# Attention denominators turned by transfers instead of VectorE, and maxima products issued behind the third score

## The chip, the cores and the metric

The kernel runs on one core of one Trainium2 chip. The metric is the device time of one execution in microseconds. Before the change the median of three runs is 3466.58 us (3465.72 to 3470.15). The execution that the profiler recorded took 3470.18 us, with a span of 3468.5 us from the first instruction to the last; all rows below are of that one.

## The reference

A two-layer block over x of 8 batches x 512 rows x 256 and a context of 8 x 1601 x 256: cross attention with 16 heads of 16, a top-1 expert layer, a second cross attention with one wide head, and a product-key memory layer. The change lies in the first one alone:

```python
v = (values @ Wv.T).reshape(N, -1, H, Dh)
k = (keys @ Wk.T).reshape(N, -1, H, Dh)
q = (query @ Wq.T).reshape(N, -1, H, Dh)
energy = jnp.einsum('nqhd,nkhd->nhqk', q, k)
attn = jax.nn.softmax(energy / jnp.sqrt(jnp.float32(EMBED_DIM)), axis=3)
out = jnp.einsum('nhql,nlhd->nqhd', attn, v).reshape(N, -1, H * Dh)
```

## The kernel before

The program is a row of stages, one block after the other: `project` writes queries, keys and values to DRAM, `attend_heads` (tiles named `at_...`, about 290 to 1450 us of the span) computes the 16-head attention, and then come the experts, the wide attention and the memory layer. Only `attend_heads` is touched.

**Units and steps.** Its work is cut into 32 units: 8 batches x 4 groups of 4 heads. A unit has 1601 keys in 13 tiles of up to 128 (the last has 65), so 52 score tiles of 128 keys x 512 queries. TensorE (PE) runs a unit as 13 steps, `for kt in range(1, KT + 1)`. In step kt it issues the four scores of key tile kt (L552, one per head j; heads 0 and 2 use the upper half of the array's rows, heads 1 and 3 the lower, so that two run side by side), two "maxima" pairs (L528), and the four value products of key tile kt-1 (L560). Step 13 takes the next unit's tile 0 as its scores. The constant `BETWEEN` says before which of the four scores the maxima pairs stand: before, 2.

**Scores to exponentials.** A score lands in one of three PSUM banks (`SBANKS`). ScalarE (ACT) takes the exponential of each (L635) into an SBUF ring, and a score waits until the exponential of the score three earlier has freed its bank: the third score of a step (s2) waits for the last exponential of the step before (exp3), the fourth (s3) for the first exponential of its own step (exp0).

**Maxima.** Softmax needs each row's maximum before the scores, as an extra operand row. So the scores are computed once more ahead of time, in 26 jobs per unit (`max_jobs`), each a pair of products into one of two PSUM banks (`MBANKS`), which VectorE (DVE) reduces (L698). Job n of a unit waits for the reduction of job n-2. Jobs 8 to 25 of unit u+1 run in steps 1 to 9 of unit u, two per step; jobs 0 to 7 of unit u+2 in steps 10 to 13. In step `TURN_AT` = 10, PE also transposes the maxima of the next unit (L538), into the bank that would be the next score's, ACT copies them out (L651), GpSimd (POOL) splits them in two parts (`split`, L748 and L749), and SyncE (SP) sends those parts into the operand tile (`rows_out`, L439). In that step the scores behind the transposition wait for one exponential more, since it has taken a bank: its third score for its own step's exp0.

**Denominators.** The value products carry columns of ones, so the accumulator of a unit holds head j's 16 outputs in rows 32j to 32j+15 and its denominators in rows 32j+16 and on. ACT copies it to `acc` (L644, `sums_out`) at the end of the unit. Then `invert` runs on DVE in three pieces, ahead of jobs 14, 16 and 18 of the maxima that DVE is reducing (`INVERT_AT`): a 32x32-block transposition of `acc` (L678) that turns the denominators into columns, a reciprocal of 128x16 numbers (L680), and a transposition of their broadcast back to rows (L682) into `den`. POOL multiplies `acc` by `den` (L757, `divide`), and SP sends the four heads to DRAM (`heads_out`, L446).

**The queue of SP.** SP issues all loads of the stage. For each of the first 28 units, as soon as the unit's products are through: `load`, twelve transfers of the keys and queries of four units on (L398, L400) and one of the values of two units on (L430); then `rows_out` for the unit two on; then `heads_out`. The last four units have no `load`. POOL's own order is `spread` (values, L737), `divide` of unit u, `split` of unit u+2, then transfers of zeros to DRAM (`clear`).

Of the kernel before, what the change touches and what calls it, by code (L numbers as in the profile page):

```python
# [13 lines left out]
F32 = mybir.dt.float32  # L14
# [9 lines left out]
P = 128  # L24
B, S, D = 8, 512, 256
# [5 lines left out]
H, DH = 16, 16  # L31
HG = 4
G = H // HG
# [27 lines left out]
def gate(eng, sem):  # L61


    eng.sem_inc(sem, 1)
# [255 lines left out]
def attend_heads(nc, sem, t):  # L320
# [14 lines left out]
    SCALE = 1.0 / float(D) ** 0.5  # L335
    UNITS = B * G
    NLOAD = 2 * 2 * len(Q_PART)
    INVERT_IN, INVERT_AT = 3, (14, 16, 18)
    TURN_AT = 10
    BETWEEN = 2  # L340
    NJ = len(max_jobs)
    PER_STEP = NJ // KT
    assert NJ == PER_STEP * KT and QT * REST <= MSPAN
# [18 lines left out]
    with Stage(nc, "at") as st:  # L362
# [5 lines left out]
        pmax, nmax = st.sb("pmax", [P, 2, HG // 2, QT, NM]), st.sb("nmax", [P, HG * QT])  # L368
        mfull, mpart = st.sb("mfull", [HG * QT, P]), st.sb("mpart", [HG * QT, 2, P], F32R)
        acc, den, o = (t["quad"][:, i, :] for i in (0, 2, 3))  # L370
        accT = t["quad"][:, 1, :].rearrange("p (b r) -> p b r", r=32)
        inv = st.sb("inv", [P, S // 32])
        bo = st.sb("bo", [P, D])
        bo_in, biased, m_copied, own_split = sem("at_bo"), sem("at_biased"), sem("at_max_copied"), sem("at_own_split")
        ps_s, ps_m, ps_o = st.ps("pss", [P, SBANKS, 512]), st.ps("psm", [P, MBANKS, 2, 512]), st.ps("pso", [P, 512])
# [9 lines left out]
        def turned_at(u):  # L385
            return ps_s[0:HG * QT, turn_slot(u), 0:P]

        own, acc_out, o_ready, o_stored, ones, inverted = (
            sem(f"at_{n}") for n in ("own", "acc_out", "o_ready", "o_stored", "ones", "inverted"))
# [25 lines left out]
        with nc.Block() as block:  # L415
            @block.sync
            def _(sp):
                def load(b, g, used=True):
                    u, v_slot = b * G + g, g % 2
                    if used:  # L420

                        sp.wait_ge(pv, (u + 1 - SLOTS) * NST + PRING)
                        for n in range(len(Q_PART)):
                            for h in range(2):
                                heads_in(sp, b, g, n, h)
                    else:
                        first_heads_in(sp, g, (0, 1) if g else (0,))

                    sp.wait_ge(v_dense_used, u + 1)
                    sp.dma_start(vd[:, v_slot, :, :].rearrange("p a c -> p (a c)"), t["v_dram"][b, g]).then_inc(v_in[v_slot], 16)  # L430

                def rows_out(b, g):

                    u = b * G + g
                    sp.wait_ge(m_parts, u + 2)
                    for h in range(2):
                        for part in range(2):
                            row = h * HALF + TERMS + part
                            sp.dma_start(qs[row:row + 1, g, :, :].rearrange("a p (q n) -> a (p q) n", n=P).bitcast(F32),  # L439
                                         mpart[h * MROWS:(h + 1) * MROWS, part, :].bitcast(F32)).then_inc(m_in, 16)  # L440

                def heads_out(b, g):

                    sp.wait_ge(o_ready, b * G + g + 2)
                    for j in range(HG):
                        sp.dma_start(t["o_dram"][b, (g * HG + j) * DH:(g * HG + j + 1) * DH],  # L446
                                     o[j * 32:j * 32 + DH, :]).then_inc(o_stored, 16)

                sp.sem_inc(m_in, 1)
                sp.sem_inc(o_stored, 1)  # L450
                for g in range(2):
                    load(0, g, False)
                rows_out(0, 0)
                load(0, 2, False)
                sp.dma_start(bo[:, :], t["bo_in"]).then_inc(bo_in, 16)
                load(0, G - 1, False)
                rows_out(0, 1)

                with sp.Fori(0, B - 1) as b:
                    for g in range(G):  # L460
                        load(b + 1, g)
                        rows_out(*((b, g + 2) if g + 2 < G else (b + 1, g + 2 - G)))
                        heads_out(b, g)
                sp.wait_ge(k_out, len(halves))
                for n, tile in t["route"].items():
                    sp.dma_start(tile.ap(), t[n + "_in"]).then_inc(t["route_in"], 16)

                sp.wait_ge(o_stored, 1 + G * HG * 16)
                sp.dma_start(t["heads0"], t["o_dram"][0].rearrange("(k p) n -> p k n", p=P)).then_inc(t["heads_in"][0], 16)
                for g in range(G):  # L470
                    if g + 2 < G:
                        rows_out(B - 1, g + 2)
                    heads_out(B - 1, g)
                sp.wait_ge(o_stored, 1 + UNITS * HG * 16)

            @block.tensor
            def _(pe):
# [92 lines left out]
                def unit(b, g):  # L570
# [12 lines left out]
                    for kt in range(1, KT + 1):  # L583
# [3 lines left out]
                        for j in range(HG):  # L587
                            if j == BETWEEN:
                                maxima(kt)
# [71 lines left out]
            @block.vector  # L661
            def _(dve):
                dve.sem_inc(m_red, MBANKS)
                for n, name in enumerate("qkv"):
                    dve.wait_ge(mixed, n + 1)
                    nc.vector.tensor_tensor(full[name][:, :, :], ps_m[:, n % 2, :, 0:D], t["wgt"][name], ALU.add).then_inc(mixed_out, 1)
                for n, dst in enumerate((t["amat"], t["cmat"])):
                    dve.wait_ge(mixed, n + 4)
                    nc.vector.tensor_copy(dst[:, :, :], ps_m[:, (n + 3) % 2, :, 0:D]).then_inc(mixed_out, 1)

                def invert(u, me, piece):

                    if piece == 0:
                        dve.wait_ge(acc_out, u + 2)

                        dve.wait_ge(o_ready, u + 1)
                        gate(dve, t["dve_gate"])
                        me.then(nc.vector.transpose(accT[:, :, :].rearrange("p b r -> p (b r)"), acc[:, :]))  # L678
                    elif piece == 1:
                        me.then(nc.vector.reciprocal(inv[:, :], accT[:, :, DH]))  # L680
                    else:
                        nc.vector.transpose(den[:, :], inv[:, :].unsqueeze(2).broadcast_to([P, S // 32, 32])).then_inc(inverted, 1)  # L682

                def maxima(u, me=None, behind=None):

                    for n, (p, q, c) in enumerate(max_jobs):
                        if behind is not None and n in INVERT_AT:
                            invert(behind, me, INVERT_AT.index(n))
                        if n == 0:

                            dve.wait_ge(m_all, u)
                        dve.wait_ge(m_mm, u * NJ + n + 1)
                        heads, found = pmax[:, :, p, :, :], ps_m[:, n % MBANKS, :, :]
                        if q is None:
                            heads, found = heads[:, :, :, c], found[:, :, 0:QT * REST].rearrange("p j (q n) -> p j q n", n=REST)
                        else:
                            heads = heads[:, :, q, c:c + 1]
                        nc.vector.tensor_reduce(heads, found, AX.X, ALU.max).then_inc(m_red, 1)  # L698
                    dve.wait_ge(m_red, (u + 1) * NJ + MBANKS)

                    dve.wait_ge(m_turned, u)

                    nc.vector.tensor_reduce(nmax[:, :], pmax[:, :, :, :, :].rearrange("p j a q c -> p (j a q) c"), AX.X, ALU.max, negate=True).then_inc(m_all, 1)


                OWN = 2
                maxima(0)
                maxima(1)
                for u in range(1, UNITS - 1):
                    maxima(u + 1, Own(dve, own, u - 1, OWN), u - 1)  # L710
                me = Own(dve, own, UNITS - 2, OWN)
                for u in range(UNITS - 2, UNITS):
                    for piece in range(INVERT_IN):
                        invert(u, me, piece)

            @block.gpsimd
            def _(pool):
# [32 lines left out]

                def divide(u):

                    pool.wait_ge(inverted, u + 1)

                    pool.wait_ge(o_stored, u * 16 * HG + 1)
                    gate(pool, t["pool_gate"])
                    nc.gpsimd.tensor_tensor(o[:, :], acc[:, :], den[:, :], ALU.mult).then_inc(o_ready, 1)  # L757
# [35 lines left out]
                for u in range(UNITS - 2, UNITS):  # L793
                    divide(u)
# [1339 lines left out]
def build(nc, ins, out, debug=None):  # L2134

    with ExitStack() as ctx:
        def sem(name):
            return ctx.enter_context(nc.semaphore(name))
# [20 lines left out]
        quad = stage_life.enter_context(nc.sbuf_tensor("quad", [P, 4, S], F32))  # L2159
# [27 lines left out]
            "v_dram": nc.dram_tensor("v_dram", (B, G, P, KT * HG * DH), F32, kind="Internal").ap(),  # L2187
            "xs_dram": xs_dram, "xs_rows": xs_dram.rearrange("e n d -> (e n) d"), "slots": slots,
            "ys_dram": ys_dram, "ys_rows": ys_dram.rearrange("e n d -> (e n) d"),
            "o_dram": nc.dram_tensor("o_dram", (B, D, S), F32, kind="Internal").ap(),  # L2190
        }
        for n in ("wq", "wk", "wv", "wo", "wr", "l1_q", "l1_k", "l1_v", "l1_oT"):
# [85 lines left out]
```

## Time and profile before

| | us |
|---|---|
| median of 3 runs | 3466.58 (3465.72 to 3470.15) |
| profiled execution | 3470.18 |
| its span | 3468.5 |
| PE busy | 3307.5 (95%) |
| DVE busy | 2446.8 (71%) |
| ACT busy | 1545.6 (45%) |
| POOL busy | 440.0 (13%) |
| maxima reductions (DVE, L698, 832 of them) | 941.7 |
| exponentials (ACT, L635, 1664 of them) | 879.7 |

The busy shares of the whole span are averages over unlike stages. What the change touches is read from the rows of the attention stage. In a row of the timeline the columns are start and duration in us, engine, line, operation, tiles and how many instructions were merged (x2), and in brackets the idle time before it with what ended it. PEld is PE's loading of weights; SPq is an issue of a transfer by SP.

### The profile page before, as it was taken

The numbers are of one execution on the slowest core, as the hardware profiler recorded it, in microseconds if no ns is written. First come the engines' busy times: TensorE is split into PE (matmuls) and PEld (weight loads), VectorE is DVE, ScalarE is ACT, GpSimd is POOL, SyncE is SP. The second block draws the span as 40 slices with busy tenths as digits, with TensorE's granted clock in tenths as the row PEclk, the third lists the DMA queues.
The fourth block names the chain that finished last, engine by engine and source line by source line (L and its number), as shares of the span: only waits on it lengthen the run. The fifth ranks groups of instructions, "written<-read, shape, count | busy, mean of one in ns | idle before, by whom it ended". The sixth has DMA issues, their size and how long they took to land. (4 is left out here: it accounts for less than half of the span.)

```text
span 3468.5 us, 60381 instructions
## 1 busy us (share of the span) xinstructions
PE 3307.5 (95%) x21500; PEld 2115.7 (61%) x21500; DVE 2446.8 (71%) x5435; ACT 1545.6 (45%) x2800; POOL 440.0 (13%) x478
## 2 busy tenths in 40 slices
PE   9988999999999999769979999969999999999999
PEld 5654333333333333358864445448889898888988
DVE  3347888888888888150016565568888888888886
ACT  3324877777788777412214343322222222222221
POOL 0022111111111100030003342300000000000000
PEclk9987999999999999679989999989999999999999
DMA  8784455454545441142111232130000000000000
GB/s 311 284 263 65 79 90 85 84 90 81 89 85 89 73 66 25 35 170 93 36 57 52 69 102 73 44 130 10 11 12 11 12 9 12 11 11 12 11 12 8
DMA packets 118247, 247.90 MB, mean 71 GB/s; under 512 B 17448, under 2 KB 71568, under 8 KB 117584
## 3 DMA queue, kind: packets, MB, share of 16 engines
q1 hardware_dynamic: 102896, 209.48, 25.7%
q0 software_dynamic: 10288, 31.21, 2.7%
q10 hardware_dynamic: 4912, 5.27, 0.5%
q8 instruction: 86, 1.41, 0.2%
q14 instruction: 65, 0.53, 0.1%
HBM read 153.07 MB, written 92.29 MB: 71 GB/s over the span
## 5 line engine op out<-in xcount | busy, mean ns | idle before, releaser
L698 DVE TENSOR_REDUCE at_pmax<-at_psm 128x2 f32<-128x1024 f32 (+1 forms) x832 | 941.7, 1179 | 153.0 <-PE at_psm L528 148.1
L635 ACT ACTIVATE ring<-at_pss 128x512 f32<-128x512 f32 (+1 forms) x1664 | 879.7, 599 | 244.8 <-PE at_pss L552 239.7
L552 PE MATMUL at_pss<-at_qs,at_ks 50*128 50x512 f32 (+1 forms) x1664 | 525.8, 480 | 20.0 <-ACT ring L635 8.4
L552 PEld LDWEIGHTS at_pss<-at_qs,at_ks 50*128 50x128 f32 (+1 forms) x1664 | 230.2, 185 | 495.2 <-ACT ring L635 437.3
L1864 PE MATMUL mt_psd<-mt_xl,mt_key_in 128*128 128x128 f32 x4096 | 490.2, 278 | 2.6 <-DMA mt_key_out<-m_out 2.6
L1864 PEld LDWEIGHTS mt_psd<-mt_xl,mt_key_in 128*128 128x128 f32 x4096 | 468.8, 193 | 4.0 <-DMA mt_key_out<-m_out 2.8
L560 PE MATMUL at_pso<-ring,at_vw 128*32 128x512 f32 (+1 forms) x3328 | 461.9, 628 | 0.0
L1890 PE MATMUL mt_psu<-mt_key_out,mt_g 128*128 128x256 f32 x2048 | 447.4, 379 | 1.3 <-DVE mt_g L2102 1.3
L1890 PEld LDWEIGHTS mt_psu<-mt_key_out,mt_g 128*128 128x128 f32 x2048 | 386.8, 190 | 52.5 <-DVE mt_g L2102 1.4
L528 PE MATMUL at_psm<-at_ks,at_qs 48*128 48x512 f32 (+1 forms) x2048 | 352.0, 404 | 25.3 <-DVE at_pmax L698 18.8
L1952 ACT ACTIVATE mt_g<-mt_psd 128x512 f32<-128x512 f32 x256 | 152.7, 597 | 350.8 <-PE mt_psd L1864 350.5
L528 PEld LDWEIGHTS at_psm<-at_ks,at_qs 48*128 48x128 f32 x2048 | 188.7, 193 | 136.9 <-DVE at_pmax L698 125.0
L2102 DVE TENSOR_TENSOR mt_g<-mt_psc,mt_g 128x512 f32<-128x512 f32 x256 | 164.3, 685 | 55.4 <-PE mt_psc L1879 54.8
L1928 ACT ACTIVATE mt_sims<-mt_psx 128x512 f32<-128x512 f32 x64 | 38.2, 597 | 344.1 <-PE mt_psx L1837 344.1
L1340 PE MATMUL aw_pss<-aw_gT,wide_ctxT 128*128 128x512 f32 (+1 forms) x416 | 184.3, 593 | 1.9 <-ACT aw_gT L1458 1.1
L1879 PEld LDWEIGHTS mt_psc<-mt_hot_w,mt_hot_m 128*128 128x128 f16 x4096 | 136.9, 98 | 36.1 <-issue 34.7
L1176 ACT ACTIVATE ex_hid<-ex_psh,ex_b 128x256 f32<-128x256 f32 x136 | 62.5, 473 | 204.0 <-PE ex_psh L1141 203.7
L2072 DVE TENSOR_TENSOR mt_hot_m<-mt_iota_m,mt_picksT 128x2048 f16<-128x2048 f16 x128 | 150.5, 1219 | 0.0
L1803 POOL DMA_DIRECT2D mt_xl<-xT_dram x32 | 18.5, 578 | 1006.4 <-PE mt_psd L1864 966.9
L1198 DVE COPY ex_xsT<-ex_pst 128x512 f32<-128x512 f32 x17 | 11.8, 692 | 188.8 <-PE ex_psh L1141 188.8
L1837 PE MATMUL mt_psx<-mk,mt_xb 128*128 128x512 f32 x256 | 127.6, 623 | 17.9 <-POOL mt_xb L1812 12.2
L2084 DVE TENSOR_TENSOR mt_hot_w<-mt_hot_y,mt_picksT 128x4096 f16<-128x4096 f16 x64 | 143.8, 2288 | 1.1
(232 smaller groups left out, 3816.9 us busy)
## 6 DMA issues: line engine op xcount, KB each, us to landing
at_ks<-k_dram SPq DMA_DIRECT2D x189, 200.1 KB, 7.0
k_dram<-pj_kp SPq DMA_DIRECT2D x16, 1601.0 KB, 8.3
xs_dram<-at_qf POOLq DMA_DIRECT2D x68, 256.0 KB, 2.9
v_dram<-pj_v SPq DMA_DIRECT2D x8, 1664.0 KB, 6.7
at_vd<-v_dram SPq DMA_DIRECT2D x32, 416.0 KB, 10.3
wide_ctxT<-ctxT SPq DMA_DIRECT2D x8, 1601.0 KB, 7.2
at_qs<-q_dram SPq DMA_DIRECT2D x189, 64.0 KB, 7.3
pj_ctx<-ctxT SPq DMA_DIRECT2D x7, 1601.0 KB, 10.9
```

The lines of the kernel that those rows point to most:

```text
L528: ins = nc.tensor.matmul(ps_m[:, n % MBANKS, h, to:to + w], qs[rows, g, p, q * P:q * P + P], ks[rows, g, p, a:a + w], start=True, stop=True)
L552: nc.tensor.matmul(ps_s[0:r, score_slot(u, n), :], ks[rows, g, j // 2, kt * P:kt * P + r], qs[rows, g, j // 2, :], start=True, stop=True). ...
L560: nc.tensor.matmul(ps_o[j * 32:(j + 1) * 32, :], vw[0:r, g % 2, kt * HG + j, :], pr[0:r, (NST * g + n) % PRING, :], start=kt == 0, stop=kt ...
L635: nc.scalar.activation(pr[0:r, (NST * g + n) % PRING, :], ps_s[0:r, score_slot(u, n), :], ACT.Exp, scale=SCALE).then_inc(expd, 1)
L698: nc.vector.tensor_reduce(heads, found, AX.X, ALU.max).then_inc(m_red, 1)
L1340: ins = nc.tensor.matmul(ps_s[0:r, slot(b, kt), :], ctxT[:, b % 2, k, kt * P:kt * P + r], gT[:, b % 2, k, :], start=k == 0, stop=k == KC - 1)
L1864: ins = nc.tensor.matmul(ps_d[:, j % 2, y * P:y * P + P], key_in[:, k, j * YB + y, :], xl[:, s, k, :], start=k == 0, stop=k == KC - 1)
L1890: ins = nc.tensor.matmul(ps_u[:, 0:D], g[:, off % 2, y, :], key_out[:, y, :], start=y == 0, stop=y == YH - 1)
L1952: nc.scalar.activation(g[:, off % 2, j * YB:(j + 1) * YB, :], ps_d[:, j % 2, :].rearrange("p (y n) -> p y n", n=P), ACT.Gelu).then_inc(g_o ...
L2072: return nc.vector.tensor_tensor(dst.rearrange("p n (m r) -> p n m r", r=RUN), iota[:, 0:cols].rearrange("p (m r) -> p m r", r=RUN).unsque ...
L2084: nc.vector.tensor_tensor(hot_w[:, off % 2, v, :, :].rearrange("p n (m r) -> p n m r", r=RUN), hot_y[:, :, :].rearrange("p n (m r) -> p n ...
L2102: nc.vector.tensor_tensor(gv, ps_c[:, tb % CRING, h, :].rearrange("p (n u y) -> p y u n", u=2, y=YH), gv, ALU.mult).then_inc(w_out, 1)
```

## The change

Three edits, all in `attend_heads`:

- `BETWEEN` goes from 2 to 3, so the two maxima pairs stand behind the third score of a step.
- DVE's two transpositions go. `sums_away` on SP waits for the accumulator's copy, sends the four denominator rows to a DRAM buffer, waits for that, and loads the buffer as 128x16 into `sums`. DVE takes the reciprocal of `sums` into `inv`, in one piece ahead of job 18, behind a wait for that load.
- `inverses_back` on SP waits for the reciprocal, sends `inv` to DRAM, waits, and loads each head's row, broadcast over 16 partitions, into `den` (four transfers). `divide` on POOL waits for those four. In SP's order both functions stand between `load` and `rows_out`.

```diff
-    INVERT_IN, INVERT_AT = 3, (14, 16, 18)
+    INVERT_AT = 18
-    BETWEEN = 2
+    BETWEEN = 3
...
+                def sums_away(b, g):
+                    u = b * G + g
+                    sp.wait_ge(acc_out, u + 2)
+                    sp.dma_start(t["sums_dram"][0], acc[DH:P:32, :]).then_inc(sums_moved, 16)
+                    sp.wait_ge(sums_moved, u * 32 + 16)
+                    sp.dma_start(sums[:, :], t["sums_dram"][0].rearrange("j (s n) -> (j s) n", n=S // 32)).then_inc(sums_in, 16)
+                def inverses_back(b, g):
+                    u = b * G + g
+                    sp.wait_ge(inverted, u + 1)
+                    sp.dma_start(t["sums_dram"][1].rearrange("j (s n) -> (j s) n", n=S // 32), inv[:, :]).then_inc(sums_moved, 16)
+                    sp.wait_ge(sums_moved, u * 32 + 32)
+                    sp.wait_ge(o_ready, u + 1)
+                    for j in range(HG):
+                        sp.dma_start(den[j * 32:j * 32 + DH, :],
+                                     t["sums_dram"][1, j:j + 1, :].broadcast_to([DH, S])).then_inc(inv_spread, 16)
...
                         load(b + 1, g)
+                        sums_away(b, g)
+                        inverses_back(b, g)
                         rows_out(*((b, g + 2) if g + 2 < G else (b + 1, g + 2 - G)))
                         heads_out(b, g)
...
-                def invert(u, me, piece):
...
+                def invert(u):
+                    dve.wait_ge(sums_in, 16 * (u + 1))
+                    nc.vector.reciprocal(inv[:, :], sums[:, :]).then_inc(inverted, 1)
...
                 def divide(u):
-                    pool.wait_ge(inverted, u + 1)
+                    pool.wait_ge(inv_spread, 64 * (u + 1))
```

How the instructions move, at three places. First SP, in one unit of the loop, from the last load to the first store of heads; before:

```order
L430 DMA at_vd<-v_dram 128x832
L435 ISA
L439 DMA at_qs<-at_mpart 1x8x128 x4
L444 REGISTER_ALU
L446 ISA
L446 DMA o_dram<-quad 16x512
```

And now (`sums_dram` is the new buffer):

```order
L430 DMA at_vd<-v_dram 128x832
L445 ISA
L446 DMA sums_dram<-quad 4x512
L447 ISA
L448 DMA at_sums<-sums_dram 128x16
L453 REGISTER_ALU
L454 DMA sums_dram<-at_inv 128x16
L455 REGISTER_ALU
L459 DMA quad<-sums_dram 16x512 x4
L435 REGISTER_ALU
L439 DMA at_qs<-at_mpart 1x8x128 x4
```

Seven transfers and their waits now stand between the load of values and the rows of the maxima, on the same queue.

Second, DVE within the maxima of one unit, 26 reductions and the gathering one (`at_nmax`); before:

```order
L698 TENSOR_REDUCE at_pmax<-at_psm 128x2 x14
L678 STREAM_TRANSPOSE quad<-quad 128x512
L698 TENSOR_REDUCE at_pmax<-at_psm 128x2 x2
L680 RECIPROCAL at_inv<-quad 128x16
L698 TENSOR_REDUCE at_pmax<-at_psm 128x2 x2
L682 STREAM_TRANSPOSE quad<-at_inv 128x512
L698 TENSOR_REDUCE at_pmax<-at_psm 128x2 x6
```

And now:

```order
L719 TENSOR_REDUCE at_nmax<-at_pmax 128x16
L714 TENSOR_REDUCE at_pmax<-at_psm 128x2 x18
L698 RECIPROCAL at_inv<-at_sums 128x16
L714 TENSOR_REDUCE at_pmax<-at_psm 128x2 x6
L714 TENSOR_REDUCE at_pmax<-at_psm 128x2x4 x2
```

The reciprocal has moved from ahead of job 16 to ahead of job 18, and the two transpositions are gone.

Third, PE in step 9 and in step 10, where the transposition of the maxima stands (L538 before, L562 now); before:

```order
L552 MATMUL at_pss<-at_qs,at_ks 128x512 x2
L528 MATMUL at_psm<-at_ks,at_qs 128x66 x16
L552 MATMUL at_pss<-at_qs,at_ks 128x512 x2
L560 MATMUL at_pso<-ring,at_vw 32x512 x4
L552 MATMUL at_pss<-at_qs,at_ks 128x512
L538 MATMUL at_pss<-ident_sb,at_nmax 16x128
L552 MATMUL at_pss<-at_qs,at_ks 128x512
L528 MATMUL at_psm<-at_ks,at_qs 128x512 x4
L552 MATMUL at_pss<-at_qs,at_ks 128x512 x2
L560 MATMUL at_pso<-ring,at_vw 32x512 x4
```

And now:

```order
L576 MATMUL at_pss<-at_qs,at_ks 128x512 x3
L552 MATMUL at_psm<-at_ks,at_qs 128x66 x16
L576 MATMUL at_pss<-at_qs,at_ks 128x512
L584 MATMUL at_pso<-ring,at_vw 32x512 x4
L576 MATMUL at_pss<-at_qs,at_ks 128x512
L562 MATMUL at_pss<-ident_sb,at_nmax 16x128
L576 MATMUL at_pss<-at_qs,at_ks 128x512 x2
L552 MATMUL at_psm<-at_ks,at_qs 128x512 x4
L576 MATMUL at_pss<-at_qs,at_ks 128x512
L584 MATMUL at_pso<-ring,at_vw 32x512 x4
```

One score has moved ahead of the four maxima products in each step; in step 10 it is the one that waits for that step's exp0.

## Rows read from the trace of the kernel before

**Rows 1.** Waits, 400 to 1400 us: total us, times, longest us.

```profile
PEld at_pss L552 <- ACT ring L635: 379.6, 565, 1.7
...
PEld at_psm L528 <- DVE at_pmax L698: 111.6, 275, 0.8
```

**Rows 2.** Timeline of an ordinary step (step 3 of unit 13).

```profile
769.17 0.50 PE L552 MATMUL at_pss<-at_qs,at_ks 50*128 50x512 f32 x2
...
769.51 0.68 PE L528 MATMUL at_psm<-at_ks,at_qs 48*128 48x512 f32 x4
...
769.77 2.07 ACT L635 ACTIVATE ring<-at_pss 128x512 f32<-128x512 f32 x4 [0.60 <-PE at_pss L552]
...
769.95 2.36 DVE L698 TENSOR_REDUCE at_pmax<-at_psm 128x2 f32<-128x1024 f32 x2 [0.30 <-PE at_psm L528]
...
770.41 0.18 PEld L552 LDWEIGHTS at_pss<-at_qs,at_ks 50*128 50x128 f32 x1 [0.42 <-ACT ring L635]
...
770.85 1.06 PE L560 MATMUL at_pso<-ring,at_vw 128*32 128x512 f32 x8
```

**Rows 3.** Windows of two units, copy to copy: length, busy us by engine, clock, DMA.

```profile
763.93:798.81 34.88, 34.05 (x223) 12.84 (x223) 30.92 (x31) 27.99 (x54) 5.03 (x7) 1.00 0.51 87
...
548.40:584.45 36.05, 34.99 (x223) 13.32 (x223) 30.93 (x31) 28.20 (x54) 5.03 (x7) 0.95 0.51 84
```

**Rows 4.** Timeline: unit 12's accumulator copied, and the last load behind it.

```profile
763.93 0.60 ACT L644 ACTIVATE quad<-at_pso 128x512 f32<-128x512 f32 x1 [0.22 <-PE at_pso L560]
...
770.06 0.36 SPq L430 DMA_DIRECT2D at_vd<-v_dram  x1
```

**Rows 5.** DMA issues of the whole span: count, KB each, median us to landing.

```profile
xs_dram<-at_qf POOLq DMA_DIRECT2D x68, 256.0 KB, 2.9
...
at_vd<-v_dram SPq DMA_DIRECT2D x32, 416.0 KB, 10.3
...
at_qs<-q_dram SPq DMA_DIRECT2D x189, 64.0 KB, 7.3
...
o_dram<-quad SPq DMA_DIRECT2D x128, 32.0 KB, 1.7
...
mt_xr<-x_dram SPq DMA_DIRECT2D x32, 128.0 KB, 2.0
```

**Rows 6.** Timeline: denominator pieces of unit 12, and the step behind (step 7).

```profile
775.23 0.24 DVE L680 RECIPROCAL at_inv<-quad 128x16 f32<-128x16 f32 x1
...
777.78 0.70 DVE L682 STREAM_TRANSPOSE quad<-at_inv 128x512 f32<-128x512 f32 x1
...
778.40 4.58 DVE L698 TENSOR_REDUCE at_pmax<-at_psm 128x2 f32<-128x1024 f32 x4
...
781.12 0.46 PE L552 MATMUL at_pss<-at_qs,at_ks 50*128 50x512 f32 x2
```

**Rows 7.** Windows and timeline around an idle stretch of PE in unit 0.

```profile
327.00:332.00 5.00, 0.11 (x4) 0.00 (x0) 0.57 (x1) 0.07 (x1) 1.35 (x4) 0.96 0.02 3
332.00:342.00 10.00, 9.91 (x40) 4.65 (x40) 5.14 (x5) 5.74 (x11) 0.88 (x1) 0.51 0.49 69
...
336.18 0.79 PE L552 MATMUL at_pss<-at_qs,at_ks 50*128 50x512 f32 x2
...
340.31 0.79 PE L552 MATMUL at_pss<-at_qs,at_ks 50*128 50x512 f32 x2
```

**Rows 8.** Timeline of step 10 of unit 13, the one with the transposition.

```profile
788.43 0.60 ACT L635 ACTIVATE ring<-at_pss 128x512 f32<-128x512 f32 x1 [0.45 <-PE at_pss L552]
...
788.47 0.97 PE L528 MATMUL at_psm<-at_ks,at_qs 48*128 48x512 f32 x4
...
789.08 0.64 PE L552 MATMUL at_pss<-at_qs,at_ks 50*128 50x512 f32 x2
```

**Rows 9.** Timeline of the end of the stage: unit 31's copy and its division.

```profile
1444.38 0.60 ACT L644 ACTIVATE quad<-at_pso 128x512 f32<-128x512 f32 x1 [3.00 <-PE at_pso L560]
...
1447.11 1.26 POOL L757 TENSOR_TENSOR quad<-quad 128x512 f32<-128x512 f32 x1 [46.41 <-DVE quad L682]
```

More of the change, by code:

```diff
@@ L370, in attend_heads @@
         acc, den, o = (t["quad"][:, i, :] for i in (0, 2, 3))
-        accT = t["quad"][:, 1, :].rearrange("p (b r) -> p b r", r=32)
-        inv = st.sb("inv", [P, S // 32])
+        sums, inv = st.sb("sums", [P, S // 32]), st.sb("inv", [P, S // 32])
+        sums_moved, sums_in, inv_spread = sem("at_sums_moved"), sem("at_sums_in"), sem("at_inv_spread")
         bo = st.sb("bo", [P, D])
@@ L470, in _ @@
                 for g in range(G):
+                    sums_away(B - 1, g)
+                    inverses_back(B - 1, g)
                     if g + 2 < G:
@@ L669, in _, with maxima @@
                     nc.vector.tensor_copy(dst[:, :, :], ps_m[:, (n + 3) % 2, :, 0:D]).then_inc(mixed_out, 1)
-                def invert(u, me, piece):
[L673 to L684, printed above, removed]
+                def invert(u):
+                    dve.wait_ge(sums_in, 16 * (u + 1))
+                    nc.vector.reciprocal(inv[:, :], sums[:, :]).then_inc(inverted, 1)
+                def maxima(u, behind=None):
                     for n, (p, q, c) in enumerate(max_jobs):
-                        if behind is not None and n in INVERT_AT:
-                            invert(behind, me, INVERT_AT.index(n))
+                        if behind is not None and n == INVERT_AT:
+                            invert(behind)
                         if n == 0:
@@ L703, in maxima @@
                     nc.vector.tensor_reduce(nmax[:, :], pmax[:, :, :, :, :].rearrange("p j a q c -> p (j a q) c"), AX.X, ALU.max, negate=True).then_inc(m_all, 1)
-                OWN = 2
                 maxima(0)
@@ L709, in _ @@
                 for u in range(1, UNITS - 1):
-                    maxima(u + 1, Own(dve, own, u - 1, OWN), u - 1)
-                me = Own(dve, own, UNITS - 2, OWN)
+                    maxima(u + 1, u - 1)
                 for u in range(UNITS - 2, UNITS):
-                    for piece in range(INVERT_IN):
-                        invert(u, me, piece)
+                    invert(u)
             @block.gpsimd
@@ L2189, in build @@
             "ys_dram": ys_dram, "ys_rows": ys_dram.rearrange("e n d -> (e n) d"),
+            "sums_dram": nc.dram_tensor("sums_dram", (2, HG, S), F32, kind="Internal").ap(),
             "o_dram": nc.dram_tensor("o_dram", (B, D, S), F32, kind="Internal").ap(),
```

## The prediction

> **What bounds the kernel now.** I read first who waits for whom in the attention stage, then one step of it instruction by instruction, then the units as wholes, then the transfers. PE's score loads wait mostly for ACT (379.6 us in 565 waits), its maxima loads less for DVE (111.6 us in 275) [rows 1]. The timeline of a step shows what those waits are worth [rows 2]. The first two scores start at 769.17, exp0 0.60 later, at 769.77; four exponentials take 2.07, so exp0 is through some 0.52 later, and s3, which needs its bank, starts its load at 770.41, 1.24 after the step began. The values follow at 770.85 and take 1.06, less the overlap with what comes behind. That loop is a step: 13 of them make the 34.88 us of a unit [rows 3], so 2.68 each. The two maxima pairs (769.51 on) lie inside the 1.24 in which PE has to wait for exp0 anyway. DVE's reductions take 2.36 of each 2.68. So the stage is bound by the ring score, exponential, score, values; DVE is close behind, not ahead.
>
> **What the change removes.** Per unit DVE loses two transpositions of 0.70 (the first is the same operation on the same shape as the one shown) and keeps a reciprocal of 0.24 [rows 6]. I count the gain as nothing: the unit that holds these three pieces is no longer than 13 of the loops above. Were a later step waiting for DVE, up to 1.4 us a unit would come back; that is a rival below.
>
> **The order of the queue.** What decides is when `sums` arrives. The accumulator is copied at 763.93, but SP first issues the thirteen transfers of `load`; the last, of the values, goes out at 770.06 [rows 4] and lands 10.3 us later by the median of its kind [rows 5], at 780.4, 16.4 after the copy. That it waits in a queue is seen from the neighbours: 64 KB of queries take 7.3 us there, but 32 KB of outputs 1.7 when nothing is ahead [rows 5]. The first new transfer, 8 KB into DRAM, is issued right behind on the same queue, so I let it land with the values or a little later: 780.6 (earliest 780.0; latest 782.1, which is 780.4 plus the 1.7 of an output). The second, back into SBUF in 64-byte pieces, can be issued only then. Nothing in the trace has its shape; nearest are 1.7 and 2.0 for outputs and for loads of 128 KB, at the far end 2.9 on POOL's queue [rows 5]. I take 2.0, as for a load: `sums` arrives at 782.6, between 781.7 and 785.0.
>
> **What waits for it.** DVE stands at its reciprocal ahead of job 18, which it now reaches a little before 777.78, where it began the last transposition [rows 6]. It is in order, so jobs 18 and on wait behind it; PE's products 20 and 21, in step 7, wait for the reductions 18 and 19; and behind product 21 on PE stands s3 of that step, with values, exponentials and everything later. Before, four reductions began at 778.40 and took 4.58, so 19 was done after two ordinary ones of 2.36 [rows 2], at 780.76, and the last scores of the step started at 781.12. Now 19 is done at arrival + 0.1 + 0.24 + 2.36, or 785.3 (0.1 for the hop, as from exp0's end near 770.29 to s3's load at 770.41 [rows 2]). The loop has no slack to give this back: 785.3 - 780.76 is 4.5 us of stall a unit (3.6 to 6.9 at the two ends). The last four units have no loads ahead of their transfers; there the transfers have 13 us and take 4. So 28 x 4.5 = **126 us** (101 to 193). A step that ran slow earlier in the unit would be absorbed, since the transfers don't wait for PE.
>
> **The clock.** During the stall PE has one pair of products to do, at about 784.1, and is otherwise idle. What idleness costs afterwards is seen in unit 0: PE was busy 0.11 of 5.00 us, and for the next 10.00 us, in which it was busy 9.91, the granted clock was 0.51, that is 1.2 of 2.4 GHz nearly throughout; a step then took 340.31 - 336.18 = 4.13 instead of 2.68 [rows 7]. That costs 10 x (1 - 2.68/4.13) = 3.5 us. A unit with only a short fall (clock 0.95 over the unit) was 36.05 - 34.88 = 1.17 longer [rows 3]. I take the middle of nothing and 3.5, 1.7, above the short fall because this idleness is far more complete, below 3.5 because the stall is shorter and broken by a pair. 28 x 1.7 = **48 us** (0 to 98). The Trainium skill, "TensorE: Matmul & The Clock Gate", Part 1, says that the clock is halved in idleness and released once the array has been busy again for a while. By that, with release soon after the engine returns, the short fall's price would hold, 28 x 1.17 = 33 us and a sum of 180; by the row of unit 0, where ten busy microseconds stayed at the half, it would be 98 and a sum of 245.
>
> **The third score ahead of the maxima.** In ordinary steps s2 needs only the previous exp3, which ends as the step begins (769.77 less the idle 0.60 before it is 769.17), so it fits in the wait for exp0 and pushes the pairs back by one product, about a quarter of a microsecond. DVE's two reductions then end near 772.5, and the next step's second pair, which needs the bank, still comes about 0.2 before s3 is due. Nothing, or up to 20 us in all if that margin is thinner. In step 10 it is different: there s2 waits for its own step's exp0, through at 788.43 + 0.60 = 789.03. Before, the pairs ran from 788.47 and both last scores started at 789.08 [rows 8]. Now the pairs stand behind s2, and s3 behind the pairs. Four products spanned 0.97 while scores ran beside them, 0.68 alone [rows 2]; part runs beside s2 in the other half of the rows. I take 0.45 (0.2 to 0.97), in 31 units: **14 us** (6 to 30).
>
> **The end.** For unit 31 nothing covers the chain. From the copy's end at 1444.98 to the division at 1447.11 it took 2.13 [rows 9]. Now: 1.7 out, 2.0 back, reciprocal 0.24, 1.7 out, four issues and a landing some 3.2, and hops, 9.3 in all: **7 us** (5 to 10). In other units the new transfers end about 5 us after the reciprocal, before POOL's `split` has anything to split, so `rows_out` isn't late.
>
> **Sum.** 126 + 48 + 14 + 7 = 195. On the profiled execution's 3470.2 that is 3665; the median shown is 3.6 lower, so I forecast **3662 us**.
>
> **Rivals.**
> - *The clock hardly falls* (the pair in the stall and marginal loads keep it up): 147 us, 3614. For it: the clock stayed at 1.00 through units with many short waits [rows 3]. Against: the row of unit 0. Part of the forecast's case; 12 of its 88 in 100.
> - *The transfers are in time, and DVE's relief counts*: it ends on the other side. The place is job 18: if `sums` arrives before about 777.7, DVE never stands, and the 1.4 us that it no longer spends come back in steps where the maxima's loads wait for it (111.6 us of such waits) [rows 1]. At most 28 x 1.4 = 39, less 14 and 7, gives 18 faster: 3449. It takes an arrival 5 us earlier than mine, so the small transfers would have to pass the loads; the queries' 7.3 us speak against that. 4 in 100.
> - *In time, and no gain*: only step 10 and the end remain, +21, 3488; with the step's price near its low end and the tail hidden, no change. 5 in 100, of which 2 without measurable change.
> - *A second wait*: `divide` so late that `split`, the rows and the next unit's scores wait too. By my times it ends 6 us before it is needed; it would add 2 to 4 us a unit, 3720 to 3780. 3 in 100.
>
> **How the numbers follow.** The lower end takes the early arrival with no fall of the clock: 101 + 6 + 5 = 112, 3579. The upper end adds the late half of the arrivals (160) to a clock price near the top (80) with 20 and 10 for the rest: 270, 3737. I give 3580 to 3740; it leaves out the rivals in time, part of the second wait, and arrivals at the very end, under 2 in 10. Measurement can tell about 0.2%, 7 us, from no change: faster 4, same 2, slower 94 in 100.
>
> **What would show it.** In the profile of the changed kernel: an idle gap of DVE of about 5 us ahead of the reciprocal in 28 units, put down to a transfer, none in the last four; PE's maxima loads waiting for DVE about 4.5 us in step 7; units of about 41 us; the granted clock at 0.5 for some microseconds behind each gap; step 10 near 3.2 us instead of 2.8. I am wrong if `sums` lands before step 6 ends, if units are still 35 us, or if the clock's price is over 3.5 us a unit.

## The result, and the profile after

The changed kernel takes 3765.94 us (median of 4 runs, 3760.81 to 3772.25) against 3466.15: a ratio of 1.0865, 95% interval 1.0847 to 1.0883, or 300 us more. The forecast was slower, 3662 in a range of 3580 to 3740; the time lies above the range. The profiled execution has a span of 3759.1 us and a mean granted clock of 0.899, against 0.961 before.

First the place where the stall was forecast: the timeline of a unit whose loads begin after the copy at 1296.57, up to its step 7.

```profile
1302.69 0.35 SPq L430 DMA_DIRECT2D at_vd<-v_dram  x1
...
1303.15 0.56 SPq L446 DMA_DIRECT2D sums_dram<-quad  x1
...
1313.21 0.35 SPq L448 DMA_DIRECT2D at_sums<-sums_dram  x1
...
1314.86 0.25 DVE L698 RECIPROCAL at_inv<-at_sums 128x16 f32<-128x16 f32 x1 [4.39 <-DMA at_sums<-sums_dram]
1315.03 4.55 DVE L714 TENSOR_REDUCE at_pmax<-at_psm 128x2 f32<-128x1024 f32 x4
...
1316.25 0.79 PE L552 MATMUL at_psm<-at_ks,at_qs 48*128 48x512 f32 x2 [3.09 <-DVE at_pmax L714]
...
1317.37 0.79 PE L552 MATMUL at_psm<-at_ks,at_qs 48*128 48x512 f32 x2 [0.33 <-DVE at_pmax L714]
...
1317.97 0.62 PE L576 MATMUL at_pss<-at_qs,at_ks 50*128 50x512 f32 x1
```

The 8 KB of sums go out at 1303.15, right behind the last load, and SP can issue the way back only at 1313.21, ten microseconds later. DVE has stood 4.39 us before its reciprocal starts, 18.3 after the copy (the prediction had the arrival at 18.7). PE waits for the reduction behind it, and the fourth score starts at 1317.97. The whole chain is the predicted one.

The transfers' rows, count, KB and median us to landing, confirm the prices of transfers with nothing ahead of them: 1.7 for the way back (2.0 in the sum).

```profile
quad<-sums_dram SPq DMA_DIRECT2D x128, 32.0 KB, 1.8
...
at_sums<-sums_dram SPq DMA_DIRECT2D x32, 8.0 KB, 1.7
```

The waits between 400 and 1600 us (total, times, longest) now have a transfer ahead of DVE, and PE's for DVE are longer than in [rows 1]:

```profile
PEld at_psm L552 <- DVE at_pmax L714: 156.4, 215, 4.0
DVE at_inv L698 <- DMA at_sums<-sums_dram: 109.6, 26, 4.9
PE at_psm L552 <- DVE at_pmax L714: 90.8, 64, 3.6
```

What was forecast far too small, the length of the clock's falls, is in the windows of whole units, copy to copy (columns as in [rows 3]): one of the last units, which have no loads; one with a short fall of the clock; one with a long fall, and of that one the stretch at the lower level alone.

```profile
1609.35:1644.86 35.51, 34.83 (x223) 13.74 (x223) 29.74 (x29) 27.69 (x55) 2.88 (x4) 1.00 0.04 10
1296.57:1337.86 41.29, 37.26 (x223) 14.69 (x223) 29.73 (x29) 27.87 (x54) 5.01 (x7) 0.92 0.47 77
1158.60:1206.20 47.60, 44.03 (x223) 17.55 (x223) 29.92 (x29) 28.04 (x54) 5.02 (x7) 0.75 0.40 66
...
1178.40:1202.30 23.90, 23.33 (x98) 9.84 (x96) 12.15 (x13) 10.72 (x21) 4.15 (x6) 0.50 0.16 45
```

Without the stall a unit takes 35.51, with it 41.3 to 48.8. In the long case PE is busy 23.33 of 23.90 us and the granted clock stays at 0.50, 1.2 GHz, all that while: nearly all of the unit that is left runs at the lower level. Ahead of it stands a stall of DVE of some four microseconds, in which PE's longest idle stretch is 2.4 to 3.6 us (3.09 in the timeline above). Counted in the trace's record of the granted clock, each of the 27 stalls after the first unit is followed by a fall, 7 of 6.8 to 10.2 us and 20 of 17.1 to 27.3, 498 us in all. At 1 - 2.68/4.13 = 0.35 of progress lost that is 175 us.

Step 10 of the unit that begins at 1296.57 answers to [rows 8]; the pairs now start behind the exponential and the fourth score behind the pairs:

```profile
1326.87 0.60 ACT L659 ACTIVATE ring<-at_pss 128x512 f32<-128x512 f32 x1 [0.82 <-PE at_pss L576]
...
1327.62 0.87 PE L552 MATMUL at_psm<-at_ks,at_qs 48*128 48x512 f32 x4
...
1328.20 0.40 PE L576 MATMUL at_pss<-at_qs,at_ks 50*128 50x512 f32 x1
```

The last score comes 1328.20 - 1326.87 = 1.33 after its exp0 starts, before 789.08 - 788.43 = 0.65. And the end of the stage, which answers to [rows 9], takes 1739.39 - 1731.03 = 8.4 us from the copy's end to the division, before 2.1:

```profile
1730.43 0.60 ACT L668 ACTIVATE quad<-at_pso 128x512 f32<-128x512 f32 x1 [3.00 <-PE at_pso L584]
...
1739.39 1.26 POOL L770 TENSOR_TENSOR quad<-quad 128x512 f32<-128x512 f32 x1 [48.64 <-DMA quad<-sums_dram]
```

### The profile page after: what moved, and what is told of

Read it like the earlier page. It is cut to its first block and busy times, and to the rows that moved or that the text cites. A ratio compares the mean times of both kernels' runs of the same rounds, so it can differ in the third digit from the quotient of the medians.

```text
span 3759.1 us, 60544 instructions
## 1 busy us (share of the span) xinstructions
PE 3520.8 (94%) x21500; PEld 2217.7 (59%) x21500; DVE 2410.5 (64%) x5371; ACT 1543.5 (41%) x2800; POOL 438.5 (12%) x478
## 5 line engine op out<-in xcount | busy, mean ns | idle before, releaser
L576 PE MATMUL at_pss<-at_qs,at_ks 50*128 50x512 f32 (+1 forms) x1664 | 614.9, 543 | 15.1 <-ACT ring L659 8.5
L552 PE MATMUL at_psm<-at_ks,at_qs 48*128 48x512 f32 (+1 forms) x2048 | 484.4, 466 | 101.3 <-DVE at_pmax L714 98.5
L576 PEld LDWEIGHTS at_pss<-at_qs,at_ks 50*128 50x128 f32 (+1 forms) x1664 | 243.4, 213 | 568.9 <-ACT ring L659 347.4
L584 PE MATMUL at_pso<-ring,at_vw 128*32 128x512 f32 (+1 forms) x3328 | 550.0, 740 | 0.0
L552 PEld LDWEIGHTS at_psm<-at_ks,at_qs 48*128 48x128 f32 x2048 | 308.1, 239 | 212.7 <-DVE at_pmax L714 176.1
L584 PEld LDWEIGHTS at_pso<-ring,at_vw 128*32 128x32 f32 (+1 forms) x3328 | 70.9, 117 | 136.4 <-ACT ring L659 76.4
L1892 PE MATMUL mt_psc<-mt_hot_w,mt_hot_m 128*128 128x64 f16 x4096 | 140.2, 193 | 0.1
## 6 DMA issues: line engine op xcount, KB each, us to landing
at_vd<-v_dram SPq DMA_DIRECT2D x32, 416.0 KB, 10.2
```

What stands on the lines that cost most here:

```text
L552: ins = nc.tensor.matmul(ps_m[:, n % MBANKS, h, to:to + w], qs[rows, g, p, q * P:q * P + P], ks[rows, g, p, a:a + w], start=True, stop=True)
L576: nc.tensor.matmul(ps_s[0:r, score_slot(u, n), :], ks[rows, g, j // 2, kt * P:kt * P + r], qs[rows, g, j // 2, :], start=True, stop=True). ...
L584: nc.tensor.matmul(ps_o[j * 32:(j + 1) * 32, :], vw[0:r, g % 2, kt * HG + j, :], pr[0:r, (NST * g + n) % PRING, :], start=kt == 0, stop=kt ...
L1892: ins = nc.tensor.matmul(ps_c[:, tb % CRING, half, n * 2 * YH:(n + 1) * 2 * YH], hot_m[:, off % 2, tok, :], hot_w[:, off % 2, v, tok, :], ...
```

## The experiments

The theory after the result: late sums stall DVE and PE by 4.1 us in 28 units (some 115 us), and the clock falls behind each stall and stays low far longer than I had allowed (some 165). The rivals: the new order of PE's products keeps the clock low; or the extra time is a backlog on DVE or contention of transfers, and the clock merely goes along.

| run | edit, against the changed kernel | us (runs) |
|---|---|---|
| e1 | pairs back behind the second score | 3755.23 (3746.83 to 3771.43) |
| e2 | kernel before, pairs alone moved | 3485.41 (3475.34 to 3490.3) |
| e3 | reciprocal ahead of job 22 | 3487.24 (3476.09 to 3490.32) |
| e4 | stall filled with full-row products | 3601.5 (3597.12 to 3604.06) |
| e5 | sums ahead of the loads | 3483.93 (3479.49 to 3487.89) |
| e6 | reciprocal ahead of job 20 | 3542.87 (3529.57 to 3548.18) |
| e7 | sums first, pairs back | 3472.81 (3466.73 to 3475.68) |
| e9 | full-row products behind the stall | 3810.21 (one) |
| e10 | kernel before, empty places at its end filled | 3449.43 (3444.92 to 3452.9) |
| e11 | score-like products behind the stall | 3916.45 (one) |
| e12 | stall filled with score-like products | 3719.21 (3695.56 to 3741.56) |

**The order of PE's products (e1, e2).**

```diff
-    BETWEEN = 3
+    BETWEEN = 2
```

> The changed kernel with the maxima pairs back behind the second score (2 instead of 3), transfers as changed. Theory (late sums stall DVE and PE about 4 us in 28 units, and the halved clock behind each stall costs the rest): only step 10 gets its 0.6 us back in 31 units, so about 3747 us, units still 41 to 48 us, clock still at 0.5 for 7 to 27 us behind each stall. Rival (the new order of PE's products is what keeps the clock low for so long): the falls become short, some 7 us each, and the time drops to about 3610 to 3650.

> The kernel before with only the maxima pairs moved behind the third score. Theory: step 10 and 11 of 31 units are 0.6 us longer together, nothing else, 3466 + 19 = 3485 us; the units without a fall of the clock last 35.5 us. Rival (the order lowers PE's activity enough for the clock to fall far more often): over 3520 us, with the granted clock of the attention stage clearly under that of the kernel before.

Put back in the changed kernel, the order returns 11 us in the medians (19 expected), of runs that scatter by 25, and the falls are as many and as long (27, 502 us): the rival is out. Moved alone in the kernel before, it costs 1.0055 (1.0038 to 1.0073), or 19.5 us, as expected. One of its units, against 34.88 in [rows 3]:

```profile
769.16:804.79 35.63, 34.77 (x223) 13.69 (x223) 30.99 (x31) 27.67 (x55) 5.02 (x7) 1.00 0.51 85
```

**Where the sums stand in the queue (e5).**

```diff
+                        sums_away(b, g)
                         load(b + 1, g)
-                        sums_away(b, g)
                         inverses_back(b, g)
```

> The changed kernel with the way out of the sums ahead of the loads in SP's order, in the 28 units that have loads. Theory: sums arrive about 4 us after the copy, as in the last units, DVE does not wait, no stall and no long fall of the clock: 3466 + 19 (step 10) + 6 (end) = 3491 us. Rival (loads held back by 3 us make the next units wait, or DVE's wait has another cause): 3550 us or more.

3484 us. The same seven transfers and the same wait on DVE, but the two of `sums_away` now stand ahead of the loads: the way back goes out 2.4 us after the copy at 768.61, and the reciprocal starts when DVE gets there, with no idle time before it.

```profile
770.97 0.36 SPq L448 DMA_DIRECT2D at_sums<-sums_dram  x1
...
782.45 0.24 DVE L698 RECIPROCAL at_inv<-at_sums 128x16 f32<-128x16 f32 x1
```

So in these units neither the transfers nor the wait cost anything by themselves; what costs is the place of `sums_away` behind `load`.

**Where DVE waits (e3, e6).** The constant `INVERT_AT` alone, 22 and 20 for 18.

> The changed kernel with the reciprocal ahead of job 22, two steps later, at about 19.1 us after the copy, behind the arrival of the sums. Theory: no stall, no fall of the clock beyond the few of the kernel before, 3466 + 19 + 6 = 3491 us; the division ends about 25.4 us after the copy, just as the split of the next maxima can begin. Rival (a second wait: the late division holds back the split and with it the next unit's scores): 3520 us or more.

> The changed kernel with the reciprocal ahead of job 20 instead of 18, one step later. The sums still arrive about 18.2 us after the copy; DVE would reach job 20 at 16.5, so the stall shrinks from 4.1 to about 1.45 us. If the loss beyond the stall is the clock and a gap of 1.4 us doesn't bring it down: 3466 + 41 + 19 + 6 = 3532 us, units of about 36.9. If even so short a gap brings it down for as long as the long one does: up to 3690 us.

At job 22 the stall is gone: 3487, as expected. At job 20 DVE waits 0.8 to 2.9 us (1.7 on average), PE's longest idle stretch is 0.4 to 1.6 us, and the time is 3543, 11 above the number for stalls alone. The windows of two of its units show what the stalls alone leave out: most are like the second, but after 7 of the 28 short stalls the clock fell, for 13.7 to 17.1 us.

```profile
826.80:870.06 43.26, 41.64 (x223) 16.66 (x223) 29.95 (x29) 28.03 (x55) 5.01 (x7) 0.80 0.43 74
907.46:943.75 36.29, 35.03 (x223) 13.68 (x223) 29.75 (x29) 27.85 (x55) 5.03 (x7) 1.00 0.53 88
```

In this execution, the slowest of the four, a stalled unit with a fall lasts 42.7 us on average and one without 36.7, so the seven falls alone cost some 42, more than those 11. Against that, a short stall adds 1.2 us to a unit instead of the 1.45 assumed, and the last unit is 5.6 shorter than in the kernel before (42.09 against 47.69); the sum isn't closed to the microsecond.

**The clock by itself (e4, e12).** PE gets work of no use while it waits, into the bank that the fourth score will overwrite. e4:

```diff
+                def fill(u, kt):
+                    n = kt * HG + HG - 1
+                    pe.wait_ge(expd, u * NST + n + 1)
+                    for _ in range(FILL):
+                        nc.tensor.matmul(ps_s[:, score_slot(u, n), :], t["ident"][:, :],
+                                         t["amat"][:, :, :].rearrange("p k d -> p (k d)"), start=True, stop=True)
...
                             if j == BETWEEN:
+                                if kt == FILL_AT and 1 <= u <= UNITS - G:
+                                    fill(u, kt)
                                 maxima(kt)
```

with `FILL_AT, FILL = 7, 4`. e12 repeats the step's own fourth score 16 times instead.

> The changed kernel, with four 128x128 by 128x512 products of no use put into PE's wait in step 7 of the 28 stalled units (they write the bank that the fourth score of the step overwrites). The stall stays; PE is no longer idle in it. Theory (clock): no fall or a rare one, units of about 39.5 us = 34.9 + 4.0 + 0.6, 3466 + 113 + 19 + 6 = about 3605 us. Rival (the cost beyond the stall is a backlog on DVE or contention of transfers, and the clock only follows it): no gain, 3760 us or, with 3.4 us of products added in 28 units, up to 3860.

> As the filled stall, but the products of no use are 16 copies of the step's own fourth score (50 rows, float32r, about 0.21 us each, 3.4 us in all) instead of four with all 128 rows. If any continuous work of PE holds the clock: no falls, units of 39.6, 3602 us. If it has to be work on most of the array's rows: the clock falls in most stalls as in the changed kernel, 3700 to 3770 us.

e4 hits its number, 3601.5 for 3605. The stall is still there: in its timeline DVE waits 4.06 us, and the pairs come at 1073.79, five microseconds after the step's first scores.

```profile
1068.91 0.74 PE L577 MATMUL at_pss<-at_qs,at_ks 50*128 50x512 f32 x3
...
1070.16 3.70 PE L584 MATMUL at_pss<-amat,ident_sb 128*128 128x512 f32 x8 [0.51 <-ACT ring L669]
1071.02 0.25 DVE L708 RECIPROCAL at_inv<-at_sums 128x16 f32<-128x16 f32 x1 [4.06 <-DMA at_sums<-sums_dram]
...
1073.79 0.74 PE L553 MATMUL at_psm<-at_ks,at_qs 48*128 48x512 f32 x4
```

But PE's longest idle stretch is now 0.51 us, the clock stays at 1.00, and all 27 units last 39.6 to 40.0:

```profile
1053.01:1092.66 39.65, 38.45 (x231) 15.13 (x231) 29.83 (x29) 27.79 (x54) 5.03 (x7) 1.00 0.48 80
```

3765.9 - 3601.5 = 164 us is thus the price of the clock alone. e12 keeps PE as busy (the longest idle stretch is again 0.51 us), with 50 rows instead of 128:

```profile
946.10 4.39 PE L586 MATMUL at_pss<-at_qs,at_ks 50*128 50x512 f32 x13 [0.51 <-ACT ring L671]
```

The clock falls behind 22 of the 27 stalls all the same. The filling is not without effect: 10 of those falls are short, 6.8 to 10.2 us, and the time is 47 us under the changed kernel's. In the windows of one unit with a long fall, whole, up to the fall, and the fall, PE is busy 18.33 of the 18.97 us before it and 20.48 of 20.48 in it:

```profile
928.98:976.73 47.75, 47.05 (x239) 20.70 (x239) 30.33 (x29) 28.02 (x54) 5.02 (x7) 0.79 0.40 66
928.98:947.95 18.97, 18.33 (x107) 7.67 (x106) 13.14 (x13) 14.50 (x28) 0.87 (x1) 1.00 0.81 111
947.95:968.43 20.48, 20.48 (x84) 9.88 (x82) 10.10 (x11) 7.35 (x14) 4.09 (x6) 0.50 0.06 20
```

**Why the falls last (e9, e11).** The same fillings behind the stall, in step 8, when the clock is already low: two full-row products (e9) or eight copies of the score (e11), 3.4 us at the halved clock either way.

> The changed kernel with two products of no use (128 rows, 128 columns, 512 wide) in step 8 of the stalled units, behind the stall instead of in it. The clock falls as before. If the attention's own products (48 to 50 rows, 32 columns) are what keep the clock from coming back, full-array products bring it back soon: falls of 6.8 to 10 us in nearly all units instead of 17 to 27 in three quarters of them, units of 44 to 46 us with the products' own 3.4 us included. Rival (how long the fall lasts depends on the moment alone): falls as long as in the changed kernel, units of about 49 to 51.

> As the filling behind the stall, in step 8, but with eight copies of the step's own fourth score (50 rows, 3.4 us at the halved clock) instead of two products with all rows. If rows matter for the clock's return: falls as long as in the changed kernel, three in four of them 17 us or more, and units longer than there by the added products. If any continuous work does it: falls mostly of 7 to 10 us, as with the full products.

Each was executed once; the count is of the 27 stalls in that execution. With full rows 19 of 27 falls end within 10.2 us, 8 last over 27; with the score's 50 rows none is shorter than 20.5. In the changed kernel 7 of 27 were short. The windows of one unit of e9 and its fall, then of e11:

```profile
943.17:988.34 45.17, 41.25 (x227) 15.65 (x227) 29.75 (x29) 27.98 (x55) 5.02 (x7) 0.89 0.40 71
961.82:972.06 10.24, 8.99 (x22) 2.90 (x24) 3.94 (x4) 2.17 (x4) 1.27 (x1) 0.50 0.06 14
```

```profile
948.93:999.53 50.60, 46.53 (x231) 19.58 (x231) 29.94 (x29) 28.02 (x55) 5.02 (x7) 0.76 0.37 63
968.96:992.86 23.90, 22.96 (x90) 10.94 (x88) 9.56 (x11) 8.48 (x17) 4.14 (x6) 0.50 0.12 40
```

In both PE is mostly busy; the products with all 128 rows bring the clock back in most units, those with 50 in none. Which of their properties does it is not shown: the two kinds differ in rows, and also in number type (float32 against float32r). Neither settles it by itself: the value products of every step have both, 128 rows in float32, though over 32 columns instead of 128 and between scores, and they run all through the long falls. e9 meets its expectation only in part: 8 long falls remain, its units last 47.4 us on average, the added products included, against 45.7 in the changed kernel, and why those eight missed is not settled. Nor is what makes 7 falls of the changed kernel short.

**Both repairs, and a version that beats both kernels (e7, e10).** e7 joins e5 and e1's edit. e10 leaves the change aside and takes up what the clock showed: in the kernel before, the second last unit has no maxima to prepare from step 10 on and the last has none at all, and in the last the clock is low. It puts pairs of no use into those places:

```diff
+                        elif kt < KT:
+                            pe.wait_ge(m_red, UNITS * NJ + MBANKS)
+                            for n in range(PER_STEP):
+                                for h in range(2):
+                                    rows = slice(h * HALF, h * HALF + TERMS)
+                                    nc.tensor.matmul(ps_m[:, n % MBANKS, h, :], qs[rows, g, 0, 0:P],
+                                                     ks[rows, g, 0, 0:MSPAN], start=True, stop=True)
```

> The changed kernel with both repairs: the sums ahead of the loads, and the maxima pairs back behind the second score. Theory: what is left of the change is the end of the stage, +6, and DVE's relief is worth nothing: 3472 us, units of 34.9. Rival (DVE's relief counts once the stall is gone): up to 1.4 us in each of 28 units, down to about 3435.

> The kernel before, with the maxima products' places in steps 10 to 12 of the second last unit and steps 1 to 12 of the last, which stand empty there, filled with pairs of no use (same shape, into the free banks, nobody waits for them). In the kernel before the clock is at 0.5 from about 1403 us to the end of the stage, and the last unit takes 47.7 us instead of 34.9. Theory (PE's own activity holds the clock, and pairs in the wait for exp0 cost nothing): the last unit takes about 35 us and the time is 3467 - 13 = 3454 us, faster than both kernels. Rival (the last units are slow for want of something else, or the pairs cost as much as they bring): 3467 or more.

e7 is at 1.0015 (1.0006 to 1.0024), 5 us over the kernel before: with both costs repaired nothing is won from the 1.4 us a unit that DVE no longer spends. e10 is at 0.9952 (0.9936 to 0.9969), 3449.43 us, faster than both. The window of the last unit, in the kernel before and then in e10:

```profile
1396.69:1444.38 47.69, 42.62 (x152) 10.47 (x150) 1.68 (x3) 25.85 (x49) 1.27 (x1) 0.57 0.01 3
```

```profile
1395.34:1428.31 32.97, 32.13 (x200) 12.22 (x198) 1.68 (x3) 25.36 (x50) 1.28 (x1) 1.00 0.02 4
```

With more work the unit is 14.7 us shorter. Here pairs of 48 rows, one in each half of the array, were enough to keep the clock up from step to step, so 128 rows in one product are not needed everywhere.

## Why the prediction was wrong

| term | predicted | measured |
|---|---|---|
| stall of 28 units | 126 (101 to 193) | 116 (e4 less the mean of e3 and e5) |
| clock behind the stalls | 48 (0 to 98) | 164 (changed kernel less e4) |
| third score ahead of the maxima | 14 (6 to 30) | 19.5 (e2) |
| end of the stage | 7 (5 to 10) | 5.4 (e7) |
| sum | 195 | 305, against 300 for the whole |

The measured terms are differences of medians, of runs that scatter by 7 to 25 us; the last unit alone lasts 38.9 to 51.0 us in the profiled executions of the changed kernel and of e1 to e7, whatever the edit. That the sum meets the whole within 5 is partly luck.

- **The queue and the wait were right** in place and size: the sums behind the loads, landing at about 18.2 against 18.7, four microseconds of stall in step 7 (4.1 for 4.5), none in the last units.
- **DVE's relief is worth nothing**, as costed: e3, e5 and e7 are free of the stall and none is faster than the kernel before.
- **Step 10** was the mechanism told, and its size was right: 3.24 us (first scores at 1326.28 and 1329.52) against 2.82 before (787.83 and 790.65), 0.42 for the 0.45 predicted. What the term lacked is step 11, 2.92 against 2.73, another 0.2.
- **The clock** is the step that failed: "I take the middle of nothing and 3.5, 1.7". A stall's fall cost 164/28 = 5.9 us, above even the upper end, and past the 3.5 that the prediction itself named as a sign of being wrong. That end was one row, ten microseconds in unit 0 [rows 7], taken as the longest a fall could last, when it was one sample of something that runs to 27 us. The row itself said more than I took from it: PE was busy 9.91 of 10.00 us and the clock had not returned, so PE being busy again did not end the fall at once, and nothing in the rows bounded it short of the unit's end. The same trace held a far longer one, which I left out: the last unit, 47.69 us at a mean clock of 0.57 with PE busy 42.62 of them (the window shown at e10). A bound drawn at the unit's end would have held the result: behind the fourth score of step 7 (781.12) the unit has 17.7 us to go, which at 4.13 for 2.68 a step become 27, or 9.6 more a unit. The Trainium skill, "TensorE: Matmul & The Clock Gate", Part 1, has the clock released by sustained activity. Here 23.33 busy microseconds of 23.90 did not release it, and e9 against e11 shows that which products keep PE busy matters. The measurement decides: of the two prices that I weighed there, the rule's was the further off.
- The rival "the clock hardly falls" had 12 in 100 and is out. "In time, and no gain" is what e3 and e5 show once the place is changed, at the predicted 3488 within 4 us. "A second wait" named 3720 to 3780, and the time lies there, but not by that mechanism: in e3 the division comes later still, behind a reciprocal 19.2 us after the copy, and its units last 35.5.

## What to carry to other kernels

A small transfer with an engine waiting for it should not be issued after bulk loads on the same queue: its price is then the queue's, ten microseconds here, instead of its own 1.7. When a change opens an idle gap on TensorE, price what follows the gap as well: in this stage of narrow products the clock stayed halved for up to 27 us, and that cost more than the gap. Where such a gap can't be closed, or where a stage runs out of its side work, products of no use in the empty places can hold the clock; four of them in each stalled unit took 164 us off the changed kernel, and pairs at the end of the stage 17 off the one before.

## What the hardware showed that was not expected

- An idle stretch of PE of 2.4 to 3.6 us was followed by up to 27.3 us of the granted clock at 0.50, though PE was busy nearly throughout (26.78 of 27.31 us in the unit that begins at 1206.20); idle stretches of 0.4 to 1.6 us were followed by a fall in 7 of 28 cases (e6).
- Being busy was not what held the clock: 3.4 us of products on 50 rows in the gap left 22 of 27 falls (e12), 3.7 us of products on 128 rows left none (e4). Rows and number type are not told apart.
- A transfer of 8 KB behind some 2 MB of loads took ten microseconds to come back (1303.15 to 1313.21); ahead of them it took 1.7 (769.23 to 770.97 in e5), as at the end of the stage (1731.05 to 1732.78).
